# Recommendation tower on one core: GpSimd's program written out over the batch tiles, with two row gathers behind each fold and no copy of the gathered rows

## The chip, the cores and the metric

The kernel runs on one core of a Trainium2 chip. The metric is the device time of one execution in microseconds (us); lower is better. The five engines of the core run their own programs and meet only at semaphores: TensorE (PE), VectorE (DVE), ScalarE (ACT), GpSimd (POOL) and SyncE (SP), which here only issues transfers.

## The reference

A batch of 1024 samples has 32 categorical fields each. Every field picks a row of 32 numbers from its own table; two rounds of field products with learned filters follow, then a small network.

```python
e = stack([tbl_f[ids[:, f]] for f in range(32)], axis=1)      # 1024 x 32 x 32
prev = e
for W in (filter_0, filter_1):
    z = einsum('bhd,bmd->bhmd', e, prev)                      # every field times every map
    prev = relu(einsum('bpd,pn->bnd', z.reshape(b, h * m, d), W[0]))
    outs.append(prev)
z = concatenate(outs, axis=1).sum(-1)                         # 1024 x 256
h = relu(concatenate([z, dense_ctx], 1) @ W_top1 + b_top1)
y = relu(h @ W_top2 + b_top2) @ W_top3
```

All tensors are float32.

## The kernel before

The batch is cut into 8 **batch tiles** of 128 samples, which lie on the 128 partitions. The 32 columns of a batch tile's rows are taken four at a time, so a batch tile has 8 **groups** and the kernel 64, numbered G = 0 to 63. A group has two **duos** of two columns each, so there are 16 duos to a batch tile and 128 in all; the loop variable `n` counts the duos of a batch tile.

What a group does, by engine:

- ACT takes the four columns of all fields out of the tile `embedded` twice, two groups ahead as `early` (L382) and one group ahead as `fields` (L373). PE turns `early` (L577), ACT writes it to `early_t` (L389), and SP sends it through memory back to the tiles `repeated` and `pairs` (L252 to L262).
- DVE multiplies `pairs` by `repeated` in two pieces (L479). PE contracts the products into `maps_sum` (L587), which are the first layer's maps.
- For the second layer PE fills banks of PSUM, called `inner` (L610, L611, L612, three matmuls to a fill), in 8 steps of four fills. Two of the four belong to ACT, which scales them by a field into the tile `scaled` (L413); two belong to DVE, which scales and adds them (L530). ACT has only two banks (`s_banks`), so PE's fill for ACT in one step waits for ACT to be done with the step before.
- POOL folds each duo of `scaled` in three additions of falling width (L311) and writes the last into `total` (L317). DVE adds `total` to an accumulator (L500, `pool_total`).

**The gathers.** POOL also fetches the table rows with indirect transfers (L297), one for each field of a batch tile: 32 for each batch tile, 256 in all, 16 KB each. Those of batch tile 0 go straight into `embedded` before the folds begin. Those of the later ones go into a tile of their own, `gathered`, and POOL issues them between its folds: ten of them "early", two behind each of the folds n = 11 to 15 of one batch tile, and the other 22 in the next, behind the folds n = 0 to 7, as 2, 3, 3, 3, 2, 3, 3, 3. Behind n = 8, 9 and 10 there are none. Before n = 11 POOL copies the next row of indices into `ids_now` (L292). SP copies the filled tile over into `embedded` (L269) ahead of its work for the last group of the batch tile, and the semaphore `embedded_ready` tells ACT so. The loop of POOL runs over the batch tiles 1 to 5; the batch tiles 0, 6 and 7 are written out. The other engines loop over pairs of groups, and SP over batch tiles.

**What ACT waits for.** In group G, ahead of its step 0, ACT makes sure that the rows of group G + 2 are in place (`early_can_be_taken`, called before step 0's scaling, although `take_early` comes behind it). For groups 6, 14, 22, ..., 54 these are the first rows of a new batch tile.

Of the kernel before, what the change touches and what calls it, by code (L numbers as in the profile page):

```python
# [28 lines left out]
P = 128  # L29
# [14 lines left out]
EARLY_FIELDS = 10  # L44
GATHER_DUOS = GROUPS_OF_BT * 2
REST_DUOS, FIRST_EARLY = 8, 11
# [28 lines left out]
def dlrm_tower(nc, dense, ids, tables, w_top1, b_top1, w_top2, b_top2, w_top3, filter0, filter1, out):  # L75
# [3 lines left out]
    with ExitStack() as ctx:  # L79
# [23 lines left out]
        ids_now = sb("ids_now", [P, FIELDS], int32)  # L103
# [44 lines left out]
        embedded_ready = sem("embedded_ready")  # L148
# [9 lines left out]
        ids_ready = sem("ids_ready")  # L158
# [64 lines left out]
        def _(sp):  # L223
# [49 lines left out]
            batch_tile(0, True)  # L273
            with sp.Fori(1, BATCH_TILES - 1) as bt:
                batch_tile(bt, True)
            batch_tile(BATCH_TILES - 1, False)
# [5 lines left out]
        def _(pool):  # L282
# [6 lines left out]
            def next_ids(bt):  # L289
                if positive(bt):  # L290
                    pool.wait_ge(ids_ready, bt)
                nc.gpsimd.tensor_copy(ids_now[:, :], ids_all[:, bass.ds(bt, 1), :].rearrange(  # L292
                    "p t f -> p (t f)")).then_inc(ids_ready, 1)
                pool.wait_ge(ids_ready, bt + 1)
# [25 lines left out]
            def batch_tile(bt, more1, more2):  # L320


                for n in range(GATHER_DUOS):
                    if more2 and n == FIRST_EARLY:

                        pool.wait_ge(rows_gathered, (bt + 2) * (16 * FIELDS))
                        pool.wait_ge(embedded_ready, (bt + 1) * 16)
                        next_ids(bt + 2)
# [375 lines left out]
```

## Time and profile before

| what | value |
|---|---|
| time, median of 3 runs | 1886.84 us (1886.75 to 1888.93) |
| the profiled execution's own time | 1888.55 us |
| its span in the profile | 1886.5 us |
| PE busy | 1779.4 us, 94% of the span |
| DVE busy | 1709.2 us, 91% |
| POOL busy | 1567.6 us, 83% |
| ACT busy | 1211.7 us, 64% |

The span runs from the first to the last record of the profile. An engine is busy while one of its instructions executes; semaphore waits and register work are not counted. Times "at 730 us" below are counted from the start of the span.

### The profile page before, as it was taken

The page shows a single profiled execution, that of the slowest core. Times are in us where ns is not written, and L with a number is a line of the kernel's source. Part 1 is how long each engine was busy: PE and PEld are TensorE (multiplying, and loading weights), DVE is VectorE, ACT ScalarE, POOL GpSimd, SP SyncE. Part 2 cuts the span into 40 slices and gives each one's busy share as a digit, 9 for nine tenths or more (in the row PEclk, how much of TensorE's full clock was granted, in tenths as well). Part 3 has the DMA queues.
Part 4 walks back from the last instruction along what each step waited for, and adds up shares of the span by engine and source line. Part 5 has one row for each costly group of instructions (what it writes and reads, how often), then busy time and mean ns, then how long its engine had stood idle before and what let it go on. Part 6 is the DMA issues. An engine that isn't in the chain of part 4 may idle for free.

```text
span 1886.5 us, 33784 instructions
## 1 busy us (share of the span) xinstructions
PE 1779.4 (94%) x6952; PEld 1292.0 (68%) x6952; DVE 1709.2 (91%) x4440; ACT 1211.7 (64%) x4368; POOL 1567.6 (83%) x782
## 2 busy tenths in 40 slices
PE   0699999999999999999999999999999999999998
PEld 0377677777776777767777777777777677777763
DVE  3399999999999999999999999999999999999992
ACT  1266676666666667666766666666676667667761
POOL 7299888997998989998889979899899987777771
PEclk9999999999999999999999999999999999999999
DMA  3212212213221211222121122113112221111100
GB/s 93 79 58 67 63 51 64 64 47 67 66 56 49 75 52 50 64 64 57 56 67 57 48 72 61 52 55 76 54 51 64 64 57 56 64 53 49 58 1 0
DMA packets 107088, 108.51 MB, mean 58 GB/s; under 512 B 40745, under 2 KB 62761, under 8 KB 107066
## 3 DMA queue, kind: packets, MB, share of 16 engines
q1 hardware_dynamic: 98873, 104.07, 17.6%
q0 software_dynamic: 8192, 4.21, 2.5%
q8 instruction: 6, 0.10, 0.0%
q14 instruction: 17, 0.13, 0.0%
HBM read 96.18 MB, written 8.39 MB: 55 GB/s over the span
## 4 chain that ended last, share of the span: by engine, by line
PE 72%; DVE 9%; POOL 9%; issue 5%; ACT 3%; DMA 2%; SPq 1%; DVEq 0%; POOLq 0%; ACTq 0%
PE inner L612 19%; PE inner L610 19%; PE inner L611 19%; PE maps_sum L587 13%; DVE pairs L479 6%; POOL scaled L311 5%; ACT scaled L413 3%; DVE scaled L530 3%; PE inner L669 2%; POOL embedded L297 2%; POOL gathered L297 1%; DMA pairs<-wrapped_fields 1%; DMA wrapped_fields<-early_t 1%; POOL total L317 0%; DMA embedded<-gathered 0%
## 5 line engine op out<-in xcount | busy, mean ns | idle before, releaser
L413 ACT ACTIVATE scaled<-inner,fields 128x128 f32<-128x128 f32 x4096 | 1115.0, 383 | 517.5 <-PE inner L612 504.3
L311 POOL TENSOR_TENSOR scaled<-scaled 128x2048 f32<-128x2048 f32 (+2 forms) x384 | 1222.1, 3183 | 200.2 <-DVE scaled L530 154.9
L530 DVE SCALAR_TENSOR_TENSOR scaled<-inner,fields,scaled 128x128 f32<-128x128 f32 x4096 | 1102.2, 339 | 83.2 <-ACT scaled L413 71.3
L610 PE MATMUL inner<-filter_high,maps_low 128*128 128x512 f32 x2048 | 916.0, 447 | 5.8 <-DVE scaled L530 4.1
L612 PE MATMUL inner<-filter_high,maps_high 128*128 128x512 f32 x2048 | 808.6, 395 | 0.0
L611 PE MATMUL inner<-filter_low,maps_high 128*128 128x512 f32 x2048 | 808.0, 395 | 0.0
L610 PEld LDWEIGHTS inner<-filter_high,maps_low 128*128 128x128 f32 x2048 | 384.8, 188 | 154.8 <-issue 33.0
L611 PEld LDWEIGHTS inner<-filter_low,maps_high 128*128 128x128 f32 x2048 | 385.1, 188 | 138.8 <-issue 60.1
L612 PEld LDWEIGHTS inner<-filter_high,maps_high 128*128 128x128 f32 x2048 | 384.2, 188 | 93.3
L587 PE MATMUL maps_sum<-pairs,filter_sum 128*128 128x512 f32 x640 | 327.5, 610 | 43.7 <-DVE pairs L479 43.7
L479 DVE TENSOR_TENSOR pairs<-pairs,repeated 128x1024 f32<-128x1024 f32 (+2 forms) x131 | 322.8, 2465 | 46.4 <-DMA pairs<-wrapped_fields 46.4
L297 POOL DMA_INDIRECT gathered<-in_tbl,ids_now x224 | 214.2, 956 | 58.9 <-issue 44.0
L500 DVE SCALAR_TENSOR_TENSOR filter_full<-total,filter_full 128x512 f32 (+1 forms) x64 | 214.6, 3353 | 2.9 <-POOL total L317 2.9
L587 PEld LDWEIGHTS maps_sum<-pairs,filter_sum 128*128 128x128 f32 x640 | 116.3, 190 | 121.9 <-DVE pairs L479 60.8
L317 POOL TENSOR_TENSOR total<-scaled 128x256 f32<-128x256 f32 x128 | 94.5, 738 | 10.0
L395 ACT ACTIVATE maps_high<-maps_sum 128x512 fp32r<-128x512 f32 x64 | 38.4, 600 | 70.8 <-PE maps_sum L587 70.8
L577 PE MATMUL turned<-identity,early 128*128 128x128 f32 x64 | 17.7, 276 | 50.5 <-ACT early L382 50.5
L483 DVE SCALAR_TENSOR_TENSOR maps_low<-maps_sum,maps_high 128x512 fp32r<-128x512 f32 x64 | 43.2, 675 | 3.9 <-ACT maps_high L395 3.9
L577 PEld LDWEIGHTS turned<-identity,early 128*128 128x128 f32 x64 | 9.0, 140 | 53.5 <-issue 49.9
L382 ACT ACTIVATE early<-embedded 128x128 f32 (+1 forms) x64 | 22.8, 356 | 35.3 <-DMA embedded<-in_tbl,ids_now 35.3
L492 DVE SCALAR_TENSOR_TENSOR pooled_wide<-maps_sum,pooled_wide 128x512 f32 (+1 forms) x64 | 43.4, 678 | 0.0
L297 POOL DMA_INDIRECT embedded<-in_tbl,ids_now x32 | 34.7, 1086 | 9.7 <-issue 9.4
(39 smaller groups left out, 166.6 us busy)
## 6 DMA issues: line engine op xcount, KB each, us to landing
pairs<-wrapped_fields SPq DMA_DIRECT2D x256, 256.0 KB
repeated<-wrapped_fields SPq DMA_DIRECT2D x64, 256.0 KB
wrapped_fields<-early_t SPq DMA_DIRECT2D x128, 64.0 KB, 1.6
pairs<-wrapped_fields SPq DMA_DIRECT2D x64, 64.0 KB, 11.9
gathered<-in_tbl,ids_now POOLq DMA_INDIRECT x224, 3.7
embedded<-gathered SPq DMA_DIRECT2D x7, 512.0 KB, 7.2
embedded<-in_tbl,ids_now POOLq DMA_INDIRECT x32, 2.5
top<-in_W_top SPq DMA_DIRECT2D x2, 256.0 KB, 3.1
```

The costliest lines, as they stand in the source:

```text
L297: pool.indirect_dma_start(landing[:, f, 0:WIDTH], None, tables[f][:, :], bass.IndirectOffsetOnAxis(ap=ids_now[:, f:f + 1], axis=0)).then_i ...
L311: nc.gpsimd.tensor_tensor(tiles[:, :, 0:width], tiles[:, :, 0:width], tiles[:, :, width:2 * width], ALU.add).then_inc(folded, 1)
L317: nc.gpsimd.tensor_tensor(here, tiles[:, :, 0:MAPS], tiles[:, :, MAPS:2 * MAPS], ALU.add).then_inc(folded, 1)
L413: last = nc.scalar.activation(scaled[:, duo, a, at:at + MAPS], s_banks[a][:, c * MAPS:(c + 1) * MAPS], ACT.Copy, scale=fields[:, par, j, i ...
L479: nc.vector.tensor_tensor(blocks, blocks, again, ALU.mult).then_inc(pairs_ready, 1)
L492: nc.vector.scalar_tensor_tensor(out=acc, in0=maps_sum[:, :], scalar=0.0, in1=acc, op0=ALU.max, op1=ALU.add).then_inc(pooled0_added, 1)
L500: nc.vector.scalar_tensor_tensor(out=acc, in0=total[:, par, :], scalar=0.0, in1=acc, op0=ALU.max, op1=ALU.add).then_inc(pooled1_added, 1)
L530: nc.vector.scalar_tensor_tensor(out=acc, in0=v_banks[step % 2 * 2 + a][:, c * MAPS:(c + 1) * MAPS], scalar=fields[:, par, duo * 2 + a, h: ...
L587: nc.tensor.matmul(maps_sum[:, :], filter0_sum[:, t, :], pairs[:, par, t, :], start=(t == 0), stop=(t == FULL)).then_inc(block_contracted, 1)
L610: nc.tensor.matmul(y[:, :], low, filter1_high[:, cols], start=True, stop=False)
L611: nc.tensor.matmul(y[:, :], high, filter1_low[:, cols], start=False, stop=False)
L612: nc.tensor.matmul(y[:, :], high, filter1_high[:, cols], start=False, stop=True).then_inc(inner_ready, 1)
```

## The change

POOL's loop is gone: its program is one straight list over all 128 duos. The 256 gathers stand in one list `rows`, by batch tile and field. The first 42 (32 and 10 ahead) are issued before the first fold, and exactly two behind each fold after that, until the list ends behind the 107th. Each gather writes into `embedded` itself and takes its index from `ids_all`; `ids_now`, its copies, the copy by SP and the semaphore `embedded_ready` are gone. ACT waits for the count of `rows_gathered` instead, in the same places. Before the first gather of a batch tile POOL waits for all earlier ones. SP loops over pairs of groups.

```diff
-EARLY_FIELDS = 10
-GATHER_DUOS = GROUPS_OF_BT * 2
-REST_DUOS, FIRST_EARLY = 8, 11
+GATHERS, AHEAD = FIELDS // (GROUPS_OF_BT * 2), 10
...
-            def batch_tile(bt, more):
-                for g in range(GROUPS_OF_BT):
-                    if more and g == GROUPS_OF_BT - 1:
-                        sp.wait_ge(rows_gathered, (bt + 2) * (16 * FIELDS))
-                        sp.dma_start(embedded[:, :, bass.ds((bt + 1) * WIDTH, WIDTH)],
-                                     gathered[:, :, :]).then_inc(embedded_ready, 16)
-                    spread_group(bt * GROUPS_OF_BT + g, g % 2)
...
+            for G in range(2):
+                spread_group(G, G)
+            with sp.Fori(1, GROUPS // 2) as pair:
+                spread_group(pair * 2, 0)
+                spread_group(pair * 2 + 1, 1)
...
-            def gather(f, landing):
-                pool.indirect_dma_start(landing[:, f, 0:WIDTH], None, tables[f][:, :],
-                                        bass.IndirectOffsetOnAxis(ap=ids_now[:, f:f + 1], axis=0)
+            def gather(bt, f):
+                if bt and f == 0:
+
+                    pool.wait_ge(rows_gathered, bt * (16 * FIELDS))
+                pool.indirect_dma_start(embedded[:, f, bt * WIDTH:(bt + 1) * WIDTH], None, tables[f][:, :],
+                                        bass.IndirectOffsetOnAxis(ap=ids_all[:, bt, f:f + 1], axis=0)
                                         ).then_inc(rows_gathered, 16)
...
             pool.wait_ge(ids_loaded, 16)
-            next_ids(0)
-            for f in range(FIELDS):
-                gather(f, embedded)
-            pool.wait_ge(rows_gathered, 16 * FIELDS)
-            next_ids(1)
-            for f in range(EARLY_FIELDS):
-                gather(f, gathered)
-            batch_tile(0, True, True)
-            with pool.Fori(1, BATCH_TILES - 2) as bt:
-                batch_tile(bt, True, True)
-            batch_tile(BATCH_TILES - 2, True, False)
-            batch_tile(BATCH_TILES - 1, False, False)
+            rows = [(bt, f) for bt in range(BATCH_TILES) for f in range(FIELDS)]
+            for bt, f in rows[:FIELDS + AHEAD]:
+                gather(bt, f)
+            for n in range(GROUPS * DUOS):
+                fold_duo(n // (GROUPS_OF_BT * DUOS), n // DUOS % GROUPS_OF_BT, n % DUOS)
+                first = FIELDS + AHEAD + n * GATHERS
+                for bt, f in rows[first:first + GATHERS]:
+                    gather(bt, f)
...
             def early_can_be_taken(G):
-                if positive(G // GROUPS_OF_BT):
-                    act.wait_ge(embedded_ready, G // GROUPS_OF_BT * 16)
+                act.wait_ge(rows_gathered, (G // GROUPS_OF_BT + 1) * (16 * FIELDS))
```

The first place is on POOL, in batch tile 0, from the end of the fold n = 10 to the end of the fold n = 11. Before, `TENSOR_TENSOR` rows are the additions of a fold and there is no gather behind n = 10:

```order
L311 TENSOR_TENSOR scaled<-scaled 128x2x256 [waits folded]
L317 TENSOR_TENSOR total<-scaled 128x256 [waits pooled1_added,folded]
L292 COPY ids_now<-ids_all 128x32 [waits ids_ready,embedded_ready,rows_gathered]
L311 TENSOR_TENSOR scaled<-scaled 128x2x1024 [waits chain_added,fill_scaled,ids_ready]
L311 TENSOR_TENSOR scaled<-scaled 128x2x512 [waits folded]
L311 TENSOR_TENSOR scaled<-scaled 128x2x256 [waits folded]
L317 TENSOR_TENSOR total<-scaled 128x256 [waits pooled1_added,folded]
L297 DMA gathered<-in_tbl,ids_now 128x32 x2
```

The same place in the changed kernel (its line numbers are 10 to 16 lower here):

```order
L295 TENSOR_TENSOR scaled<-scaled 128x2x256 [waits folded]
L301 TENSOR_TENSOR total<-scaled 128x256 [waits pooled1_added,folded]
L281 DMA embedded<-in_tbl,ids_all 128x32 x2
L295 TENSOR_TENSOR scaled<-scaled 128x2x1024 [waits chain_added,fill_scaled]
L295 TENSOR_TENSOR scaled<-scaled 128x2x512 [waits folded]
L295 TENSOR_TENSOR scaled<-scaled 128x2x256 [waits folded]
L301 TENSOR_TENSOR total<-scaled 128x256 [waits pooled1_added,folded]
L281 DMA embedded<-in_tbl,ids_all 128x32 [waits rows_gathered]
L281 DMA embedded<-in_tbl,ids_all 128x32
```

The last two rows of a batch tile are now fetched behind its predecessor's fold n = 10, where before the fetching had ended behind n = 7; the copy of indices is gone, and the wait for earlier rows stands behind n = 11.

The second place is on ACT, at the start of a group in its loop: the wait for the rows of group G + 2, and step 0 with its two times four scalings. Before:

```order
L410 ISA [waits fields_turned,embedded_ready]
L413 ACTIVATE scaled<-inner,fields 128x128 [waits inner_ready]
L413 ACTIVATE scaled<-inner,fields 128x128 x3
L410 REGISTER_ALU
L413 ACTIVATE scaled<-inner,fields 128x128 [waits inner_ready]
L413 ACTIVATE scaled<-inner,fields 128x128 x3
L382 ISA
L382 ACTIVATE early<-embedded 128x128
```

The changed kernel:

```order
L368 ISA [waits fields_turned,rows_gathered]
L371 ACTIVATE scaled<-inner,fields 128x128 [waits inner_ready]
L371 ACTIVATE scaled<-inner,fields 128x128 x3
L368 REGISTER_ALU
L371 ACTIVATE scaled<-inner,fields 128x128 [waits inner_ready]
L371 ACTIVATE scaled<-inner,fields 128x128 x3
L340 ISA
L340 ACTIVATE early<-embedded 128x128
```

Nothing has moved on ACT; the wait in the first row is for the gathers themselves instead of for SP's copy of them.

## Rows read from the trace of the kernel before

**Rows 1.** The page: busy time by engine; the chain that ended last, by engine.

```profile
PE 1779.4 (94%) x6952; PEld 1292.0 (68%) x6952; DVE 1709.2 (91%) x4440; ACT 1211.7 (64%) x4368; POOL 1567.6 (83%) x782
...
PE 72%; DVE 9%; POOL 9%; issue 5%; ACT 3%; DMA 2%; SPq 1%; DVEq 0%; POOLq 0%; ACTq 0%
```

**Rows 2.** Busy time by stretch, one group each, from contraction to contraction.

```profile
core 0: us, PE busy (x) PEld busy (x) DVE busy (x) ACT busy (x) POOL busy (x), PEclk, DMA share, GB/s
...
730.30:757.26 26.96, 26.96 (x109) 19.89 (x108) 25.29 (x69) 18.71 (x69) 24.50 (x13) 1.00 0.20 57
757.26:784.18 26.92, 26.92 (x108) 19.87 (x108) 25.30 (x69) 18.70 (x69) 24.47 (x13) 1.00 0.20 59
784.18:812.60 28.42, 27.02 (x109) 19.88 (x108) 27.84 (x69) 18.70 (x69) 26.41 (x15) 1.00 0.22 62
812.60:840.40 27.80, 27.03 (x109) 19.88 (x108) 27.23 (x69) 18.71 (x69) 25.44 (x14) 1.00 0.19 55
```

**Rows 3.** POOL in order of time: start, duration, what, idle before.

```profile
730.34 8.80 POOL L311 TENSOR_TENSOR scaled<-scaled 128x2048 f32<-128x2048 f32 x3
...
740.10 0.96 POOL L297 DMA_INDIRECT gathered<-in_tbl,ids_now  x1
741.37 0.94 POOL L297 DMA_INDIRECT gathered<-in_tbl,ids_now  x1 [0.30 <-issue]
743.38 10.72 POOL L311 TENSOR_TENSOR scaled<-scaled 128x2048 f32<-128x2048 f32 x3 [1.07 <-DVE scaled L530]
...
757.29 8.80 POOL L311 TENSOR_TENSOR scaled<-scaled 128x2048 f32<-128x2048 f32 x3
...
785.47 8.81 POOL L311 TENSOR_TENSOR scaled<-scaled 128x2048 f32<-128x2048 f32 x3
...
1431.12 10.72 POOL L311 TENSOR_TENSOR scaled<-scaled 128x2048 f32<-128x2048 f32 x3 [1.15 <-DVE scaled L530]
```

**Rows 4.** DVE in order of time, the instructions that stretch.

```profile
732.62 2.88 DVE L500 SCALAR_TENSOR_TENSOR filter_full<-total,filter_full 128x512 f32 x1
...
786.49 4.14 DVE L500 SCALAR_TENSOR_TENSOR filter_full<-total,filter_full 128x512 f32 x1
...
800.29 4.68 DVE L479 TENSOR_TENSOR pairs<-pairs,repeated 128x1536 f32<-128x1536 f32 x1
```

**Rows 5.** Busy time by stretch: groups 1 to 53, then 54 to 62.

```profile
93.79:1557.50 1463.71, 1430.91 (x5672) 1053.33 (x5672) 1401.42 (x3656) 991.21 (x3605) 1299.76 (x645) 1.00 0.21 60
1557.50:1800.59 243.09, 242.91 (x963) 178.84 (x963) 227.63 (x621) 167.89 (x611) 185.92 (x73) 1.00 0.16 54
```

**Rows 6.** The gathers' line from 740.0 to 742.8 us, behind an even fold.

```profile
DMA to landing us min/median/max: 2.4/2.4/2.4
```

**Rows 7.** The gathers' line from 755 to 758 us, behind an odd fold.

```profile
DMA to landing us min/median/max: 3.9/4.8/5.8
```

**Rows 8.** ACT and PE in order of time, at the start of a group.

```profile
742.01 2.18 ACT L413 ACTIVATE scaled<-inner,fields 128x128 f32<-128x128 f32 x8 [0.62 <-PE inner L612]
...
743.91 0.39 PE L610 MATMUL inner<-filter_high,maps_low 128*128 128x512 f32 x1
...
744.61 0.40 PE L610 MATMUL inner<-filter_high,maps_low 128*128 128x512 f32 x1
```

**Rows 9.** POOL in order of time: two gathers with a gap.

```profile
577.82 2.16 POOL L297 DMA_INDIRECT gathered<-in_tbl,ids_now  x1 [3.25 <-ACT scaled L413]
...
1374.94 0.96 POOL L297 DMA_INDIRECT gathered<-in_tbl,ids_now  x1 [1.44 <-issue]
```

**Rows 10.** Busy time by stretch: two batch tiles, and the group with the second gap.

```profile
463.00:685.87 222.87, 216.59 (x858) 158.80 (x857) 211.82 (x553) 149.60 (x546) 195.72 (x99) 1.00 0.20 59
685.87:906.03 220.16, 215.79 (x858) 159.03 (x857) 211.22 (x553) 149.61 (x546) 196.03 (x98) 1.00 0.22 60
...
1363.79:1391.07 27.28, 27.00 (x108) 19.88 (x108) 25.71 (x69) 18.70 (x69) 24.58 (x13) 1.00 0.19 56
```

**Rows 11.** POOL in order of time: the first copy of indices.

```profile
3.38 0.21 POOL L292 COPY ids_now<-ids_all 128x32 int32<-128x32 int32 x1 [1.99 <-DMA ids_all<-in_ids]
```

More of the change, by code:

```diff
@@ L102, in dlrm_tower @@
         ids_all = sb("ids_all", [P, BATCH_TILES, FIELDS], int32)
-        ids_now = sb("ids_now", [P, FIELDS], int32)
         gathered = sb("gathered", [P, FIELDS, WIDTH])
@@ L147, in dlrm_tower @@
         rows_gathered = sem("rows_gathered")
-        embedded_ready = sem("embedded_ready")
         stored = sem("stored")
@@ L157, in dlrm_tower @@
         low_ready = sem("low_ready")
-        ids_ready = sem("ids_ready")
         fields_ready = sem("fields_ready")
@@ L263, in spread_group @@
                              rows(DIST * FULL, 0, 1)).then_inc(moved_loaded[par][FULL], 16)
-            def batch_tile(bt, more):
-                for g in range(GROUPS_OF_BT):
-                    if more and g == GROUPS_OF_BT - 1:
-                        sp.wait_ge(rows_gathered, (bt + 2) * (16 * FIELDS))
-                        sp.dma_start(embedded[:, :, bass.ds((bt + 1) * WIDTH, WIDTH)],
-                                     gathered[:, :, :]).then_inc(embedded_ready, 16)
-                    spread_group(bt * GROUPS_OF_BT + g, g % 2)
[L273 to L276, printed above, removed]
+            for G in range(2):
[3 more added lines that the diff above has]
+                spread_group(pair * 2 + 1, 1)
             sp.wait_ge(y_ready, 2)
@@ L318, in fold_duo @@
                                         ALU.add).then_inc(folded, 1)
[L320 to L328, printed above, removed]
-                    fold_duo(bt, n // DUOS, n % DUOS)
-                    if more1 and n < REST_DUOS:
-                        rest = FIELDS - EARLY_FIELDS
-                        for f in range(n * rest // REST_DUOS, (n + 1) * rest // REST_DUOS):
-                            gather(EARLY_FIELDS + f, gathered)
-                    if more2 and n >= FIRST_EARLY:
-                        duos = GATHER_DUOS - FIRST_EARLY
-                        for f in range((n - FIRST_EARLY) * EARLY_FIELDS // duos,
-                                       (n + 1 - FIRST_EARLY) * EARLY_FIELDS // duos):
-                            gather(f, gathered)
-            pool.wait_ge(ids_loaded, 16)
-            next_ids(0)
-            for f in range(FIELDS):
-                gather(f, embedded)
-            pool.wait_ge(rows_gathered, 16 * FIELDS)
-            next_ids(1)
-            for f in range(EARLY_FIELDS):
-                gather(f, gathered)
-            batch_tile(0, True, True)
-            with pool.Fori(1, BATCH_TILES - 2) as bt:
-                batch_tile(bt, True, True)
-            batch_tile(BATCH_TILES - 2, True, False)
-            batch_tile(BATCH_TILES - 1, False, False)
+            pool.wait_ge(ids_loaded, 16)
+            rows = [(bt, f) for bt in range(BATCH_TILES) for f in range(FIELDS)]
[6 more added lines that the diff above has]
+                    gather(bt, f)
         @block.scalar
@@ L375, in early_can_be_taken @@
             def early_can_be_taken(G):
-                if positive(G // GROUPS_OF_BT):
-                    act.wait_ge(embedded_ready, G // GROUPS_OF_BT * 16)
+                act.wait_ge(rows_gathered, (G // GROUPS_OF_BT + 1) * (16 * FIELDS))
                 if positive(G):
@@ L424, in group @@
                         take_maps(G + 1, 1 - par)
-            act.wait_ge(rows_gathered, 16 * FIELDS)
+            early_can_be_taken(0)
             take_early(0)
```

6 lines of the change are left out of this document (removed).

## The prediction

> **What bounds the kernel now.** I read the page first [rows 1]. PE is busy for 94% of the span and carries 72% of the chain that ended last, but POOL and DVE have 9% of that chain each, so PE isn't alone. The next view cuts the span at the contraction that each group makes, one stretch to a group [rows 2]. Two kinds of groups stand side by side. In one kind the stretch is as long as PE's busy time, 26.92 us of 26.92: PE is the bound, at a granted clock of 1.00. In the other the stretch is 28.42 or 27.80 us and PE is busy for 27.02 of it. POOL is busy for 26.41 us of that group, with gaps of 0.30 us between gathers which are issue time and not rest, so POOL has nothing left there.
>
> What makes the difference is POOL's order in time [rows 3]. Call the fold of a group's first duo even and that of its second odd. At 730.34 us an even fold starts; 9.76 us later, at 740.10, its first gather starts, the second at 741.37, and the odd fold starts at 743.38 only because POOL had to wait 1.07 us for DVE. This is the stretch with two gathers behind each fold. At 785.47 us the next batch tile has reached its folds with three gathers, each of which costs 1.27 us (741.37 less 740.10). One more per fold takes 2.5 us a group where 1.07 is free, so POOL is late, and lateness costs DVE too: its addition of `total` takes 4.14 us instead of 2.88 when the even fold starts only 1.0 us before it (785.47 against 786.49) instead of 2.3 (730.34 against 732.62), and the products of `pairs` take 4.68 us [rows 4]. PE then waits for those products.
>
> From group 1's contraction to group 54's the trace has 53 group stretches in 1463.71 us, 27.62 us each; the nine after that, in which no gather is left, take 243.09 us, 27.01 each [rows 5].
>
> **The change, part by part.** *Even spacing.* The folds with three gathers go, and all of the first 107 folds have two. That is the state of the first two rows of [rows 2], 26.92 and 26.96 us a group, call it 26.93. It is stable where it occurs: POOL's rest before the odd fold was 1.07 us at 743 us and 1.15 at 1431 us [rows 3], so it is neither used up nor does it live on rest saved before. 53 groups at 26.93 are 1427.3 us, against 1463.7: 36.4 us less. The nine later groups keep their 27.01.
>
> *The rows come later.* This is the price. The last two rows for batch tile k + 1 were fetched behind fold n = 7 and copied by SP a group before ACT wanted them. Now they are fetched behind n = 10, the even fold of group 5, and ACT asks for them ahead of step 0 of group 6. A group's start in the trace tells by how much that misses. An even fold at 730.34 has its second gather at 741.37 [rows 3]; gathers behind an even fold land 2.4 us after their start [rows 6], so at 743.77. ACT begins step 0 of the next group at 742.01, and now its wait stands before that: it starts 1.8 us late. PE comes back to ACT's two banks at 743.91 and 744.61 [rows 8]. ACT's eight scalings take 2.18 us, so the first bank is free at 743.1 and the second at 744.19, 0.8 and 0.4 us ahead of need. With 1.8 us more, the second is free at 745.99 and PE is 1.4 us late. PE has no rest in such a group, so this stays: 7 batch tiles by 1.4 is 9.8 us. Behind ACT's wait stand its scalings, and behind those DVE's step 0, also 1.8 us late; but DVE's product of `pairs` stretches only until the odd fold's first addition is over, so it starts later and ends about where it did. The take of `fields` three steps on asks for rows that are there by then.
>
> *Gaps in POOL that I keep.* Two gathers came late for a reason that the profile doesn't name: 3.25 us idle and 2.16 us for the 114th of all gathers, and 1.44 us idle before the 227th [rows 9], 113 gathers apart. The batch tile with the first took 222.87 us against 220.16, the group with the second 27.28 against 26.92 [rows 10]: 2.7 and 0.35 us. The count of gathers stays, so I keep both. From below they cost nothing (1.07 us of rest a group absorbs the second and perhaps part of the first); from above 5.4 us, the first one's whole length. I take 3.0.
>
> *SP's copies, index copies, the loop.* The copies go from SP's queue; where PE is busy throughout [rows 2], a quicker queue of SP has nobody who waits for it, so 0. The index copy between the folds n = 10 and 11 lies in POOL's rest, 0; the very first, at 3.38 us for 0.21 us [rows 11], stands before the gathers and goes with its wait: 0.4 us, with 0.2 as the lower bound. For the loop's turn the trace has 757.29, the first fold of batch tile 3: it starts without idle time [rows 3], so the turn costs nothing and nothing is won.
>
> The Trainium skill, "Runtime: NRT & Kernel Launch", section "Instruction fetch mechanics", says that a taken branch outside a small window forces a fetch of code before execution goes on, and that straight code is read ahead with its cost mostly hidden. By that the written-out program would win something at each of POOL's loop turns; by the row at 757.29 there is nothing to win, and I go by the row. "DMA: Bandwidth & Descriptors", section "Anatomy of one DMA", gives a transfer from GpSimd about 2.0 us plus its bytes by 436 GB/s, an estimate of 2.04 us for 16 KB; by it ACT would be 1.45 us late, PE 1.05, and the seven waits 7 us instead of 10. The trace has 2.4, and that is used.
>
> *Sum.* 1886.5 − 36.4 + 9.8 − 0.4 = 1859.5 if the gaps cost nothing, 1862.5 with their 3.0 kept. The profiled execution's own time was 1888.55, 2.05 above its span; the median of the runs, 1886.84, is 1.7 below that time. From the median, 1886.84 − 24.0 gives **1863 us**.
>
> **Rivals.**
>
> *The wait is hidden, or the gaps are.* If PE's lead at a batch tile's sixth group absorbs ACT's wait, 36.8 us stand: 1850. Against it: PE's instructions at 743.91 and 744.61 follow at their full rate, the second bank has 0.4 us to spare, and no row shows more. Between 1850 and 1858: 0.13.
>
> *The last rows land late.* Behind an odd fold gathers took 3.9 to 5.8 us to land [rows 7], while the loads of `pairs` were under way. If the gathers behind n = 10 meet such traffic too, they land up to 3.4 us later, ACT is up to 5.2 us late and PE 4.8: seven times that is 34 us, and the time 1887. At 4 us to landing it is 3.0 us each, 21 in all: 1874. For it: the rows now go into `embedded` at a stride that the trace of before has only at the start. Against it: the time within a group is what sets the traffic, and that stays. 0.17, mostly below 1875.
>
> *The even state doesn't hold.* With gathers behind every fold there are no longer three folds without any, in which POOL caught up. Groups that lose the rest of 1.07 us run at 28.1 us, the mean of the two slow stretches, 1.18 above 26.93; if that befalls 20 of the 53, 24 us are gone and the time is 1887. Against it: the wait at group 6 gives POOL time instead of taking it. 0.03, for about no change.
>
> *Slower: POOL's own code.* The program has twice the folds and gathers written out. If POOL had to stand for its code, the first 1.07 us a group are free; with 24 us over 53 groups (0.45 us) above that, 1.5 us a group decides, and at 2.5 the time is 1863 + 76 = 1939. For it: more code than any stretch of before. Against it: in the rows of before POOL stands without a cause only at the two gathers of [rows 9]. 0.04.
>
> *It doesn't do what it says.* The gathers are on POOL in program order and can't be spaced otherwise, so I give this nothing of its own.
>
> **How the numbers follow.** The forecast with 1858 to 1868 has 0.63, the cheaper rival 0.13, late landing 0.17, no change 0.03, slower 0.04. The range must leave out at most 2 in 10: from 1853 (most of the cheaper rival) to 1872 (the lower half of late landing). A change of 0.2% is 3.8 us, about what a measurement of this kernel can tell; all but the last two rivals and the end of late landing are faster: 0.92 faster, 0.03 the same, 0.05 slower.
>
> **What would show it.** Each step has its sign in the profile of the changed kernel. Groups of 26.9 us in all batch tiles, with POOL resting about 1 us before each odd fold. Seven groups near 28.3 us, 215 us apart, each with ACT standing about 2.4 us before step 0, put down to a gather, where it stood 0.62. The addition of `total` at 2.9 us and the large product at 3.2 us throughout. The 114th gather late again, and one batch tile longer by some 2.7 us. I am wrong if ACT's early wait is missing or over 3 us, if POOL's rest is gone, or if POOL shows gaps between additions that no engine explains.

## The result, and the profile after

The changed kernel takes 1873.1 us, the median of 4 runs (1871.95 to 1874.88), where the kernel before took 1887.17 on the same chips (4 runs, 1886.75 to 1888.93). The ratio is 0.9924, with an interval of 0.9907 to 0.9942: 14 us less, and 24 were forecast. The profiled execution took 1873.98 us, with a span of 1872.0. The forecast of 1863 and the upper end of its range, 1872, are both too low.

The page first, against [rows 1]: busy time by engine, and the chain that ended last.

```profile
PE 1785.1 (95%) x6952; PEld 1297.4 (69%) x6952; DVE 1640.3 (88%) x4440; ACT 1207.5 (65%) x4368; POOL 1566.1 (84%) x774
...
PE 78%; POOL 12%; DVE 3%; issue 3%; DMA 2%; ACT 1%; SPq 1%; DVEq 0%; ACTq 0%; POOLq 0%
```

DVE has lost 69 us of busy time. Two lines of the page hold it (busy us and mean ns of one): the products of `pairs` and the addition of `total`, the two instructions of [rows 4], which had 322.8 and 214.6 us before.

```profile
L437 DVE TENSOR_TENSOR pairs<-pairs,repeated 128x1024 f32<-128x1024 f32 (+2 forms) x131 | 288.4, 2202 | 46.5 <-DMA pairs<-wrapped_fields 46.5
L458 DVE SCALAR_TENSOR_TENSOR filter_full<-total,filter_full 128x512 f32 (+1 forms) x64 | 173.7, 2714 | 2.9 <-POOL total L301 2.9
```

PE has gained 5.7 us with the same 6952 matmuls, which nothing in the forecast speaks of.

Busy time by stretch is the view that answers to [rows 2, 5, 10]. Below are groups 1 to 53 and 54 to 62; then a plain group, the first group of the new kind and its successor; a plain and a stretched group late in the program; and two batch tiles, the second with the 114th gather. (A boundary may be read at the first or at the second matmul of a contraction, 0.17 us apart; the lengths agree.)

```profile
92.73:1540.77 1448.04, 1437.89 (x5673) 1059.10 (x5672) 1332.12 (x3656) 987.88 (x3606) 1297.12 (x636) 1.00 0.19 58
1540.77:1786.72 245.95, 243.98 (x964) 179.57 (x962) 228.09 (x621) 167.30 (x612) 186.95 (x75) 1.00 0.15 54
...
201.02:228.07 27.05, 27.05 (x108) 19.96 (x108) 25.37 (x69) 18.64 (x69) 24.48 (x13) 1.00 0.18 60
228.07:256.36 28.29, 27.39 (x109) 19.90 (x108) 23.83 (x69) 18.55 (x69) 25.71 (x14) 1.00 0.20 54
256.36:283.40 27.04, 27.04 (x108) 19.98 (x108) 24.53 (x69) 18.64 (x69) 23.43 (x12) 1.00 0.18 59
...
1076.14:1103.19 27.05, 27.05 (x109) 19.99 (x108) 25.36 (x69) 18.65 (x69) 24.48 (x12) 1.00 0.21 58
1103.19:1132.68 29.49, 27.65 (x108) 19.81 (x108) 25.89 (x69) 18.53 (x69) 24.73 (x14) 1.00 0.20 56
...
256.36:473.94 217.58, 216.70 (x857) 159.73 (x857) 200.66 (x552) 149.07 (x545) 195.93 (x97) 1.00 0.20 58
473.94:696.15 222.21, 218.46 (x858) 160.67 (x857) 199.23 (x552) 149.19 (x545) 195.68 (x97) 0.99 0.18 57
```

The groups of 28.42 and 27.80 us are gone, as forecast. But a plain group takes 27.05 us where 26.93 was forecast, and the seven groups in which ACT waits for rows are of two kinds, four near 28.3 us and three of 29.49.

POOL and ACT in order of time, in the first of the seven, against [rows 3, 8]:

```profile
237.86 0.96 POOL L281 DMA_INDIRECT embedded<-in_tbl,ids_all  x1
239.13 0.94 POOL L281 DMA_INDIRECT embedded<-in_tbl,ids_all  x1 [0.31 <-issue]
241.25 10.91 POOL L295 TENSOR_TENSOR scaled<-scaled 128x2048 f32<-128x2048 f32 x3 [1.18 <-DVE scaled L488]
...
241.52 2.17 ACT L371 ACTIVATE scaled<-inner,fields 128x128 f32<-128x128 f32 x8 [2.34 <-DMA embedded<-in_tbl,ids_all]
```

The second gather starts at 239.13 and ACT's scaling at 241.52: ACT has stood 2.34 us for the rows (2.4 was forecast), and the gathers landed 2.3 us after their start. POOL still rests 1.18 us before its odd fold.

The late gathers, against [rows 9], POOL in order of time:

```profile
587.07 0.95 POOL L281 DMA_INDIRECT embedded<-in_tbl,ids_all  x1 [6.14 <-DVE scaled L488]
...
1362.34 0.96 POOL L281 DMA_INDIRECT embedded<-in_tbl,ids_all  x1 [1.38 <-issue]
```

They are still the 114th and the 227th. The first now stands behind 6.14 us of idle time and takes 0.95, together 7.09 us. Before, it had 3.25 us of idle time and took 2.16, together 5.41: 1.7 us more.

### The profile page after: what moved, and what is told of

Its sections match the earlier page's. It is cut to its first block, busy times and chain, and to the rows that moved or that the text cites. A ratio compares the mean times of both kernels' runs of the same rounds, so it can differ in the third digit from the quotient of the medians.

```text
span 1872.0 us, 33481 instructions
## 1 busy us (share of the span) xinstructions
PE 1785.1 (95%) x6952; PEld 1297.4 (69%) x6952; DVE 1640.3 (88%) x4440; ACT 1207.5 (65%) x4368; POOL 1566.1 (84%) x774
## 4 chain that ended last, share of the span: by engine, by line
PE 78%; POOL 12%; DVE 3%; issue 3%; DMA 2%; ACT 1%; SPq 1%; DVEq 0%; ACTq 0%; POOLq 0%
PE inner L568 21%; PE inner L570 21%; PE inner L569 21%; PE maps_sum L545 13%; POOL scaled L295 8%; POOL embedded L281 3%; DVE scaled L488 2%; PE inner L627 2%; DMA embedded<-in_tbl,ids_all 1%; ACT scaled L371 1%; DVE pairs L437 1%; POOL total L301 1%; DMA pairs<-wrapped_fields 1%; DMA wrapped_fields<-early_t 1%; PE turned L535 0%
## 5 line engine op out<-in xcount | busy, mean ns | idle before, releaser
L570 PE MATMUL inner<-filter_high,maps_high 128*128 128x512 f32 x2048 | 812.6, 397 | 0.0
L437 DVE TENSOR_TENSOR pairs<-pairs,repeated 128x1024 f32<-128x1024 f32 (+2 forms) x131 | 288.4, 2202 | 46.5 <-DMA pairs<-wrapped_fields 46.5
L281 POOL DMA_INDIRECT embedded<-in_tbl,ids_all x256 | 250.9, 980 | 71.4 <-issue 47.8
L458 DVE SCALAR_TENSOR_TENSOR filter_full<-total,filter_full 128x512 f32 (+1 forms) x64 | 173.7, 2714 | 2.9 <-POOL total L301 2.9
L405 ACT ACTIVATE embedded<-inner,bias 128x512 f32<-128x512 f32 x12 | 8.2, 687 | 34.8 <-PE inner L627 34.8
```

The lines of the kernel that those rows point to most:

```text
L281: pool.indirect_dma_start(embedded[:, f, bt * WIDTH:(bt + 1) * WIDTH], None, tables[f][:, :], bass.IndirectOffsetOnAxis(ap=ids_all[:, bt, ...
L437: nc.vector.tensor_tensor(blocks, blocks, again, ALU.mult).then_inc(pairs_ready, 1)
L458: nc.vector.scalar_tensor_tensor(out=acc, in0=total[:, par, :], scalar=0.0, in1=acc, op0=ALU.max, op1=ALU.add).then_inc(pooled1_added, 1)
L570: nc.tensor.matmul(y[:, :], high, filter1_high[:, cols], start=False, stop=True).then_inc(inner_ready, 1)
```

## The experiments

Theory A: the even spacing gives the gain, and ACT's wait for rows (the seven stretched groups) takes some of it back. Theory B: the rest is the changed kernel's plain group, 27.05 against 26.93 us, which belongs to the written-out program. Theory C: those 0.12 us come from addresses that have shifted, since a tile of 128 bytes on each partition (`ids_now`) and two semaphores are gone. The rivals are the chip itself, SP's loop, and the late gather. (A "plain" group is one in which ACT doesn't wait for rows and no gather is late.) Each edit is against the changed kernel, unless it says otherwise. All spans are of the profiled execution.

### Rows further ahead

```diff
-GATHERS, AHEAD = FIELDS // (GROUPS_OF_BT * 2), 10
+GATHERS, AHEAD = FIELDS // (GROUPS_OF_BT * 2), 20
```

> The changed kernel with 20 gathers ahead of the first fold instead of 10. Every batch tile's last rows are then fetched behind its predecessor's fold n = 5 instead of n = 10, more than two groups before ACT asks for them; the ten more at the start fit into the 30.8 us in which POOL waits for the first fold. Theory A (ACT's early wait for the gathers costs 1.24 us in the batch tiles 0 to 3 and 2.44 us in 4 to 6): all seven groups take 27.05 us, 12 us less, about 1861 us. Theory B (the stretched groups come from something else that recurs with the batch tile, as the wait of POOL before a tile's first gather): they stay, within 2 us of the changed kernel's time. On the late gather: if it follows the count of gathers it is again the 114th, now five duos (about 68 us) earlier in the span; if it follows time or code it stays near 580 us.

Measured: 1860.9 us, ratio 0.9855 (0.9838 to 0.9871), span 1859.0. ACT no longer waits for a gather in the loop, no group of 28.3 or 29.5 is left, and the 53 and the nine groups show it:

```profile
93.30:1529.29 1435.99, 1433.92 (x5673) 1058.24 (x5672) 1342.94 (x3656) 991.53 (x3606) 1289.90 (x628) 1.00 0.19 58
1529.29:1772.86 243.57, 243.43 (x964) 179.62 (x962) 227.43 (x621) 167.97 (x612) 185.81 (x72) 1.00 0.16 54
...
798.37:825.42 27.05, 27.05 (x108) 19.98 (x107) 25.34 (x69) 18.71 (x70) 24.49 (x13) 1.00 0.18 58
```

The median is 12 us lower, and theory A's second half stands. The 12 aren't the waits alone, though: over the 62 groups the trace is 14.4 us shorter, of which 12.3 are the waits and some 2.2 the late gathers, which cost less where they now fall; what lies before and behind the groups took 1.4 us more. The clean price of the waits is in the experiment that moves ACT's wait, below. The long gap is still at the 114th gather, now 3.17 us and in an earlier place; its group took 28.82 us, 1.8 over the others:

```profile
513.11 0.96 POOL L281 DMA_INDIRECT embedded<-in_tbl,ids_all  x1 [3.17 <-DVE scaled L488]
```

The plain group stays at 27.05 us: those 0.12 us have nothing to do with the wait.

### The kernel before, once more

No edit; one run, profiled on the same chip as the others of its call.

> The kernel before, unchanged, profiled on the same chip as the others of this call. It tells whether PE's own rate belongs to the chip or to the kernel. In the changed kernel's trace a fill of three matmuls took 0.703 us where the trace of before had 0.700, and an undisturbed group 27.05 us where before had 26.92. If this is the chip: this run and the changed kernel's, both on this chip, have the same fill time. If it is the kernel: this one has the shorter fill time, 0.700 us, and groups of 26.93 us with two gathers behind each fold.

Measured: 1890.27 us, span 1888.2, and 26.93 us for its plain groups, where the changed kernel on the same chip (next section) has 27.05. The chip is not the cause. A line of each page (busy us and mean ns of one) says where part of PE's time goes. In this trace the line is:

```profile
L612 PE MATMUL inner<-filter_high,maps_high 128*128 128x512 f32 x2048 | 808.7, 395 | 0.0
```

And in the changed kernel's, on the same chip:

```profile
L570 PE MATMUL inner<-filter_high,maps_high 128*128 128x512 f32 x2048 | 812.7, 397 | 0.0
```

The same matmul, 2 ns longer each. The first two traces had 808.6 us and 395 ns before, 812.6 us and 397 ns after.

### The changed kernel, once more

No edit.

> The changed kernel once more, on the chip of this call. Time 1873 us within 2. Seven stretched groups again; whether they are 1.24 or 2.44 us long may fall differently, if they are decided by which of DVE's product and POOL's second addition reaches the shared port first (0.04 us apart in the first trace).

Measured: 1874.09 us, ratio 0.9924 (0.9907 to 0.994), span 1872.7. The 114th gather is 6.72 us late this time. Of the seven stretched groups four took 28.2 to 28.3 us and three 29.5, as before, but at other places: the mix isn't tied to a batch tile.

### The old spacing in the written-out program

```diff
+            done = FIELDS + AHEAD
...
-                first = FIELDS + AHEAD + n * GATHERS
-                for bt, f in rows[first:first + GATHERS]:
+                k, m = n // 16, n % 16
+                count = 0
+                if k < BATCH_TILES - 1 and m < 8:
+                    count = (m + 1) * 22 // 8 - m * 22 // 8
+                elif k < BATCH_TILES - 2 and m >= 11:
+                    count = 2
+                for bt, f in rows[done:done + count]:
...
+                done += count
```

> The changed kernel (written-out program, gathers straight into embedded, no copy) with the old counts behind the folds: 2, 3, 3, 3, 2, 3, 3, 3, then none behind three, then 2 behind each of five. Theory A (the gain is from the even spacing alone, and ACT's early wait is its price): batch tiles take 220.2 us as before, there is no wait of ACT for gathers, and the time is 1886 to 1888 us, the same as the kernel before. Rival (part of the gain is from the direct landing, the missing copy or the missing loop): it comes out between, by 3 us or more under the kernel before.

Measured: 1890.65 us (10 runs), ratio 1.0014 (1.0004 to 1.0024), span 1888.0. The slow groups are back, on plain ones of 27.05:

```profile
756.89:783.95 27.06, 27.06 (x109) 19.97 (x108) 25.34 (x69) 18.72 (x70) 24.50 (x13) 1.00 0.20 58
783.95:812.39 28.44, 27.14 (x109) 19.97 (x108) 27.78 (x69) 18.70 (x70) 26.43 (x15) 1.00 0.23 60
812.39:840.25 27.86, 27.11 (x108) 19.96 (x107) 27.25 (x69) 18.70 (x70) 25.45 (x14) 1.00 0.17 58
```

So the whole gain is the even spacing. The written-out form, the dropped copies and the gathers straight into `embedded` together win nothing; they cost 2.6 us. What each of them does by itself this run can't tell.

### The dropped tile, declared again

From here on the edits stand on 20 rows ahead, except where they say otherwise.

```diff
+        ids_now = sb("ids_now", [P, FIELDS], int32)
```

> 20 gathers ahead, and the tile ids_now (128 bytes in each partition) declared again but unused, so that every tile behind it stands at its old address. The 0.12 us that an undisturbed group takes longer than before are partly PE's: a fill of three matmuls takes 0.703 us instead of 0.700. Theory C (the 128 bytes by which all later tiles moved make PE's reads slower): fills of 0.700 us again, groups of 26.99 us or less, 3 to 6 us less than with 20 gathers ahead alone, 1855 to 1858 us. Rival (the program's form or the semaphores' numbers): nothing changes, 1861 us.

Measured: 1858.23 us, ratio 0.984 (0.9824 to 0.9856), span 1856.5. Nothing uses the tile; it only moves the tiles declared after it by 128 bytes on each partition. Among them are `maps_high` and `maps_low`, which PE loads as weights, and tiles of the other engines; the filters, which PE streams, are declared ahead of it and stay. The matmul's line with 20 rows ahead, and then line and stretch with the tile:

```profile
L570 PE MATMUL inner<-filter_high,maps_high 128*128 128x512 f32 x2048 | 811.8, 396 | 0.0
...
L571 PE MATMUL inner<-filter_high,maps_high 128*128 128x512 f32 x2048 | 808.7, 395 | 0.0
...
797.40:824.41 27.01, 27.01 (x109) 19.88 (x107) 25.38 (x69) 18.64 (x70) 24.47 (x13) 1.00 0.20 59
```

PE's matmul is back at 395 ns and the group at 27.01: theory C holds for 0.05 of the 0.12 us. Over the 62 groups it is 3.0 us (1676.6 against 1679.6). The medians differ by 2.7 us from 20 rows ahead, which ran on another chip, and by 1.6 from the next section's kernel, which ran on this one. Why the offset matters to PE stays open.

The 0.05 us are what is left of more. A fill of three matmuls takes 0.700 us instead of 0.703, which makes 0.10 us over the 32 fills of a group. But PE then stands longer ahead of the next contraction: with 20 rows ahead its last matmul and the contraction start 0.31 us apart (at 817.69 and 818.00 us), with the tile 0.37 us apart (735.61 and 735.98). What it waits for there is shown under the order of a fold's two waits.

### The dropped semaphores, declared again

```diff
+        embedded_ready = sem("embedded_ready")
...
+        ids_ready = sem("ids_ready")
```

> 20 gathers ahead, and the two semaphores embedded_ready and ids_ready declared again but unused, so that the others have their old numbers. Theory C (addresses) and the rival that it is SyncE's loop expect no change, 1861 us and groups of 27.05. If the numbers of the semaphores matter, groups come near 26.93 and the time to 1855 to 1858.

Measured: 1859.85 us, ratio 0.985 (0.9834 to 0.9867), groups of 27.05 us, the matmul at 396 ns. No part of it.

### ACT's wait moved to where the rows are used

Ten rows ahead, as changed.

```diff
-                    if more2 and step == EARLY_AFTER:
-                        early_can_be_taken(G + 2)
                     for a in range(2):
...
                     if more2 and step == EARLY_AFTER:
+                        early_can_be_taken(G + 2)
                         take_early(G + 2)
```

The wait stands behind step 0's scalings here.

> The changed kernel with its 10 gathers ahead; ACT's wait for the rows of group G + 2 stands behind step 0's scaling, directly before the copy that needs them, instead of ahead of it. Theory A: the rows land 0.4 us after ACT would have started its scaling's last fourth, at about the time at which the scaling is done, so the wait costs next to nothing: no group over 27.3 us, and ACT's wait for gathers falls from 2.4 us to under 0.5 each; time 12 us less than the changed kernel, 1861 to 1862 us, though every gather is issued where the changed kernel issues it. Rival (it is the late landing itself that disturbs, by POOL or the port): still stretched groups, 1873 us. The 114th gather still late, and PE standing for over 2 us behind it as in the changed kernel, which costs this one some 3 us that 20 ahead may be spared: 1864 us is within theory A.

Measured: 1861.53 us, ratio 0.9858 (0.9842 to 0.9875), span 1860.5. No stretched group is left. Over the 62 groups the trace is 12.1 us shorter than the changed kernel's, with the late gathers in the same places: this is the price of the seven waits. One moved line gives it back, so what PE stood for was ACT's scalings behind the wait, not the rows. The 114th gather was 6.30 us late, in a group of 31.55 us:

```profile
579.16:610.71 31.55, 28.71 (x108) 20.92 (x107) 24.28 (x69) 18.76 (x70) 24.92 (x13) 0.95 0.17 50
```

### SP's loop as before

```diff
-            for G in range(2):
-                spread_group(G, G)
-            with sp.Fori(1, GROUPS // 2) as pair:
-                spread_group(pair * 2, 0)
-                spread_group(pair * 2 + 1, 1)
+            for G in range(GROUPS_OF_BT):
+                spread_group(G, G % 2)
+            with sp.Fori(1, BATCH_TILES - 1) as bt:
+                for g in range(GROUPS_OF_BT):
+                    spread_group(bt * GROUPS_OF_BT + g, g % 2)
+            for G in range(GROUPS - GROUPS_OF_BT, GROUPS):
+                spread_group(G, G % 2)
```

> 20 gathers ahead, and SyncE's program as before: batch tile 0 and 7 written out, a loop over the batch tiles 1 to 6 with eight groups in it, without the copy. Theory C (addresses): no change, 1861 us, groups 27.05. If SyncE's short loop slows the others (its branch and fetches of code every 54 us), groups in the loop come to 26.93 to 26.99 us and the time to 1855 to 1858.

Measured: 1859.71 us, ratio 0.9851 (0.9834 to 0.9867), groups of 27.05 us. No part of it either.

### The order of a fold's two waits

On 20 rows ahead with the tile declared.

```diff
+                pool.wait_ge(chain_added, (G * DUOS + duo + 1) * V_ADDS)
                 pool.wait_ge(fill_scaled, (G * DUOS + duo + 1) * (2 * S_FILLS))
-                pool.wait_ge(chain_added, (G * DUOS + duo + 1) * V_ADDS)
```

The first wait as written (`fill_scaled`) comes true early, the second (`chain_added`, DVE's additions) last. Without the exchange the trace has an instruction of POOL's own for a semaphore wait between DVE's last addition and the odd fold (at 729.57 us, ahead of the fold at 729.68 below); with it there is none there (ahead of 700.41).

> 20 gathers ahead, ids_now kept as a pad, and in each fold the two waits written in the other order, so that in the program the fold's first addition itself carries the wait for chain_added, which ends last, as it did in POOL's loop before; written out, that wait had become an instruction of its own ahead of the addition. Theory D (that instruction starts each fold 0.06 us later, and with it DVE's product, which stretches until the fold's first addition is over, and PE's contraction): groups of 26.93 to 26.95 us instead of 27.00, 3 to 4 us less than the padded kernel, 1854 to 1855 us. Rival (PE is the bound and the fold's start has slack): no change, 1858 us.

Measured: 1855.19 us, ratio 0.9825 (0.9808 to 0.9843), span 1851.3. A stretch, and an odd fold of POOL:

```profile
821.85:848.79 26.94, 26.94 (x109) 19.87 (x108) 25.29 (x69) 18.70 (x70) 24.52 (x13) 1.00 0.22 57
...
700.41 10.71 POOL L296 TENSOR_TENSOR scaled<-scaled 128x2048 f32<-128x2048 f32 x3 [1.03 <-DVE scaled L489]
```

The same row without the exchange, with the tile declared:

```profile
729.68 10.71 POOL L296 TENSOR_TENSOR scaled<-scaled 128x2048 f32<-128x2048 f32 x3 [1.14 <-DVE scaled L489]
```

The rest before the odd fold is 0.11 us shorter in these two rows. Over 44 plain groups of each trace the fold starts 0.08 us behind the end of DVE's last addition with the exchange and 0.15 without, 0.065 us sooner. The group takes 26.93 us again: the other 0.07 of the 0.12. This is the fastest kernel of all, 18 us under the changed one.

How it reaches PE is in the rows that follow those folds: DVE's product of `pairs`, PE's last matmul before the contraction, and the contraction. With the exchange first, then without:

```profile
703.42 3.22 DVE L438 TENSOR_TENSOR pairs<-pairs,repeated 128x1536 f32<-128x1536 f32 x1
706.40 0.39 PE L571 MATMUL inner<-filter_high,maps_high 128*128 128x512 f32 x1
706.69 1.13 PE L546 MATMUL maps_sum<-pairs,filter_sum 128*128 128x512 f32 x2
...
732.66 3.26 DVE L438 TENSOR_TENSOR pairs<-pairs,repeated 128x1536 f32<-128x1536 f32 x1
735.61 0.39 PE L571 MATMUL inner<-filter_high,maps_high 128*128 128x512 f32 x1
735.98 1.13 PE L546 MATMUL maps_sum<-pairs,filter_sum 128*128 128x512 f32 x2
```

The product ends 6.23 and 6.24 us after the fold's start, whenever it started itself, and PE's contraction starts 0.05 and 0.06 us behind it. A fold that is 0.07 us late makes the product and the contraction 0.07 us late. PE shows no idle time for it only because the modelled end of the matmul before reaches over the gap; from start to start it is 0.29 us with the exchange and 0.37 without.

So the two causes don't simply add. At the slower pace of the changed kernel PE reaches this place later and finds the product nearly done: from start to start it is 0.32 us, the median over its groups, only 0.02 over the 0.30 of the kernel with the exchange. The other 0.10 of the 0.12 us is PE's own pace. With the tile back PE is early and stands for the product, which takes 0.05 of the 0.10 away again until the waits are exchanged. What the exchange gives without the tile no run shows.

### Rows less far ahead: 8

```diff
+GATHERS, AHEAD = FIELDS // (GROUPS_OF_BT * 2), 8
```

> The changed kernel with 8 gathers ahead instead of 10: the last two rows of a batch tile come behind fold n = 11, one duo later. Theory A in dose: fold n = 11 starts when group 5 is done and takes 11.5 us, its second gather starts 12.8 us after that and lands 2.4 us later, so ACT is late by 15.2 + 1.4 = 16.6 us and PE by 16.2, seven times: 113 us over the kernel without the wait, about 1974 us, and somewhat more if PE's granted clock falls after so long a stop. Theory B (something else stretches the seven groups): nothing like this, 1873 us.

Measured: 1969.84 us, ratio 1.0429 (1.0411 to 1.0448), span 1968.0. The last rows of a batch tile now stand behind n = 11, the odd fold of the group. One of seven groups, and ACT in order of time:

```profile
227.82:270.27 42.45, 28.96 (x109) 21.35 (x108) 23.88 (x69) 18.75 (x70) 23.51 (x14) 0.84 0.13 37
...
254.09 2.17 ACT L371 ACTIVATE scaled<-inner,fields 128x128 f32<-128x128 f32 x8 [15.01 <-DMA embedded<-in_tbl,ids_all]
```

The seven are 15.4 to 16.3 us over 27.05. With two gathers fewer ahead the kernel is 4.3% slower than before instead of 0.8% faster: the change stands one fold away from a cliff.

### Rows a little further ahead: 12

```diff
+GATHERS, AHEAD = FIELDS // (GROUPS_OF_BT * 2), 12
```

> The changed kernel with 12 gathers ahead: the last rows come behind fold n = 9, one duo earlier, and land even at the slow 5.8 us some 6 us before ACT asks. Theory A: no wait, undisturbed groups of 27.05 us throughout, 1861 us (20 ahead: 1860.9), with 1 to 3 us more if the 114th gather falls where POOL has no rest.

Measured: 1860.77 us, ratio 0.9852 (0.9835 to 0.987), span 1859.3, no stretched group. Twelve do what twenty do. The time by rows ahead is 1970, 1873, 1861 and 1861 us for 8, 10, 12 and 20: a cliff, a step and a floor.

## Why the prediction was wrong, point by point

The sum was 1862.5 for the span and the span is 1872.0. Over the 62 groups the trace has 1448.04 + 245.95 = 1694.0 us; the forecast's terms make 1427.3 + 243.1 + 9.8 + 3.0 = 1683.2. Those 10.8 us are three terms:

| term | forecast | measured | difference |
|---|---|---|---|
| plain group | 53 at 26.93, nine at 27.01 | 62 at 27.05 | +6.4 and +0.4 |
| ACT's wait, seven groups | 7 x 1.4 = 9.8 | 4 x 1.24 + 3 x 2.44 = 12.3 | +2.5 |
| late 114th and 227th gather | 3.0 | 222.21 − 217.58 = 4.6 | +1.6 |

Together 10.9. The first contraction came 0.9 us sooner (92.9 against 93.8) where 0.4 was forecast, and what follows the last group took 0.9 us less; that leaves 9.5. Neither of these two tells anything: in the second trace of the kernel before the first contraction came 1.8 us later than in the first. (The 4.6 holds 0.1 us by which the two batch tiles' stretched groups differ; the group with the 114th gather alone is 31.55 us, 4.5 over a plain one.)

**Even spacing: right as a mechanism, mis-sized.** The step that failed is "26.92 and 26.96 us a group, call it 26.93". That was read from rows of the looped program of POOL. The nine later groups of [rows 5], 27.01 us each, come from the part of POOL that was already written out; the forecast had them and kept them apart instead of asking why groups with less work on POOL take longer. 27.01 us is also what the written-out form takes in every group when the tile is in its place, and with the fold's waits exchanged both fall to 26.93 (the nine take 242.44 us). So rows of before showed 0.08 us a group, 4.2 of the 6.4 us, as the price of the written-out form. The rest is PE's slower pace with the tile gone, and no row of before could have told that. In the changed kernel itself the pace has the larger share, 0.10 of the 0.12 us, because it hides most of the other.

**The rows come later: right in place and in ACT's wait, half right in price.** ACT stood 2.33 to 2.44 us where 2.4 was forecast, in seven groups. PE's stop for ACT shows as 0.88 us of idle time in a row below (1117.88). In four groups it is the whole cost, 1.24 us each where 1.4 was forecast. In the other three PE stops a second time, for DVE's product (1125.09, again 0.88), and the group costs 2.44 us; the sum had this second stop at nothing. What the forecast got wrong is the sentence that DVE's product of `pairs` "ends about where it did". In the seven groups DVE's step 0 is late too, and its product starts almost together with the end of the odd fold's first addition. Who comes first is a matter of 0.1 us. POOL's first addition, its second and DVE's product in a group of 28.3 us, then the second addition, the product and PE in one of 29.49:

```profile
898.70 4.58 POOL L295 TENSOR_TENSOR scaled<-scaled 128x2048 f32<-128x2048 f32 x1 [1.21 <-DVE scaled L488]
...
903.35 4.04 POOL L295 TENSOR_TENSOR scaled<-scaled 128x1024 f32<-128x1024 f32 x1
...
903.40 1.75 DVE L437 TENSOR_TENSOR pairs<-pairs,repeated 128x1536 f32<-128x1536 f32 x1
...
1121.02 2.40 POOL L295 TENSOR_TENSOR scaled<-scaled 128x1024 f32<-128x1024 f32 x1
...
1121.10 3.94 DVE L437 TENSOR_TENSOR pairs<-pairs,repeated 128x1536 f32<-128x1536 f32 x1
...
1117.88 0.50 PE L568 MATMUL inner<-filter_high,maps_low 128*128 128x512 f32 x1 [0.88 <-ACT scaled L371]
...
1125.09 1.12 PE L545 MATMUL maps_sum<-pairs,filter_sum 128*128 128x512 f32 x2 [0.88 <-DVE pairs L437]
```

At 903.40 the product takes 1.75 us and POOL's second addition 4.04; at 1121.10 the product takes 3.94 us and the addition 2.40, and PE stands for the product. One of the two stretches each time, never both. In the fourteen such groups of the changed kernel's two traces the product takes 1.75 us in the eight in which it starts at most 0.06 us after the addition (903.40 against 903.35 here), and 3.87 to 3.95 in the six in which it starts 0.07 or more after it (1121.10 against 1121.02). The Trainium skill, "SBUF — State Buffer", section "Who interferes with whom", says that a DVE instruction with two inputs in SBUF contends with a GpSimd instruction that reads SBUF, and that the order of issue decides who blocks. By that rule POOL's second addition got in first at 1121.10 and the product at 903.40, and the trace agrees as far as it goes: 3.94 against 1.75 us for the same instruction, with POOL's addition the other way round. The order of issue itself is not in the rows, where POOL's addition starts first by 0.05 us or more in both, and no experiment set this order by itself. The forecast knew the long product of [rows 4] and didn't ask what a later start would do to it.

**The late gathers: kept, rightly, and they cost more.** 4.6 us instead of 3.0. The rows before the stop and after it, PE in order of time:

```profile
595.59 0.39 PE L570 MATMUL inner<-filter_high,maps_high 128*128 128x512 f32 x1
598.78 0.50 PE L568 MATMUL inner<-filter_high,maps_low 128*128 128x512 f32 x1 [2.81 <-ACT scaled L371]
...
600.40 0.63 PE L569 MATMUL inner<-filter_low,maps_high 128*128 128x512 f32 x1
...
602.86 0.40 PE L569 MATMUL inner<-filter_low,maps_high 128*128 128x512 f32 x1
...
600.00:602.00 2.00, 2.00 (x5) 1.61 (x6) 2.00 (x9) 1.64 (x6) 2.00 (x1) 0.50 0.04 8
```

PE stood 3.0 us beyond its usual pace of 0.23 us between matmuls, and then the granted clock was 0.50, the lower of its two levels (1.2 instead of 2.4 GHz): the ten steps from 598.78 to 602.86 took 4.08 us where 2.3 are usual, 1.7 us more. 3.0 and 1.7 make the 4.6 of the table, but for rounding. Before, PE's stops behind that gather were 1.17, 1.18 and 1.45 us and no such stretch followed. The forecast had no term for the clock; its 3.0 was for both gaps as they stood before, and the first had grown from 3.25 to 6.14 us.

**Costed at nothing.** SP's copies, the index copies between folds and the turn of POOL's loop: together they win nothing, by the old spacing in the written-out form (2.6 us slower and not faster); no run takes them one by one. SP's loop: no change, shown by its own experiment. That the written-out form has a cost of its own was missed. The 0.4 us for the very first index copy is under what the start differs by from one execution to the next, so no run shows it.

**The rivals.** The hidden wait is out: ACT's wait is there. Late landing is out: 2.3 us to landing in the row above, and ACT's wait is never over 2.44 us in the seven groups. POOL's rest held (1.18 us), and POOL shows no gap that an engine doesn't explain but the two late gathers. So neither a rival nor the forecast's range holds the time; three small terms, all on the same side, do.

## What to carry to other kernels

When a copy through a buffer of its own goes away, its content gets a new deadline: put the consumer's wait directly ahead of the use, and take the number fetched ahead from a sweep, since here the last rows one fold later cost 97 us, and either remedy (one fold earlier, or one line moved) gave 12 us. Size a new steady state from rows of the same form of program as the new one, and read an unexplained 0.08 us a group as a warning when 53 groups hang on it. When kernels are compared to find a cause, keep the tiles' addresses the same: an unused tile of 128 bytes a partition was worth 3.0 us over the groups here. And when two small costs meet at the same instruction, don't add up what each experiment gives: one can hide the other.

## What the runs showed of the hardware that was not expected

- **PE's pace changes with the addresses of tiles in SBUF.** With `maps_high`, `maps_low` and the tiles of the other engines moved by 128 bytes on each partition, and nothing else changed, the same 2048 matmuls take 811.8 instead of 808.7 us, a fill of three 0.703 instead of 0.700, and a group 27.05 instead of 27.01. The cause stays open, and whether it is PE's own operands or another engine's too.
- **The order of two semaphore waits ahead of one instruction** was worth 0.065 us at the start of a fold on POOL and 0.07 us a group, 3.0 us between the medians of the two kernels.
- **The 114th and the 227th indirect transfer are late** in each of the kernels, wherever they stand in the program: the 114th starts behind 3.1 to 3.4 us of idle time with 8, 12 and 20 rows ahead, where it is the second gather behind an even fold, and behind 6.1 to 6.7 with 10 ahead, where it is the second behind an odd one. The place follows the count, 113 apart; the 227th has 1.05 to 1.45 us. What POOL waits for there stays open; gathers behind an odd fold are also those that took longer to land in [rows 7].
- **A stop of PE costs more than its length.** After 3.2 us between two matmuls the granted clock was 0.50 and 1.7 us more were lost. With 8 rows ahead and a stop of 13.49 us it was so again, and PE's next matmuls stood 0.43 us apart instead of 0.23:

```profile
255.28 0.80 PE L568 MATMUL inner<-filter_high,maps_low 128*128 128x512 f32 x1 [13.49 <-ACT scaled L371]
...
258.43 0.63 PE L569 MATMUL inner<-filter_low,maps_high 128*128 128x512 f32 x1
...
255.40:258.80 3.40, 3.40 (x8) 2.68 (x9) 2.38 (x9) 2.75 (x12) 0.00 (x0) 0.50 0.00 0
```
